# The context's transfer cut in two: columns and context first, weights after

**Profile.** The page is one execution under the profiler, slowest core; times in us unless marked ns, Lnnn a source line. Parts: engine busy times, 40 slices in busy tenths (PEclk is TensorE's granted clock), DMA queues, the critical chain, the costliest instruction groups (busy, mean ns, idle before and its releaser), DMA issues.

```text
span 203.7 us, 3548 instructions; the slowest of 8 cores (202.1 to 203.7 us)
## 1 busy us (share of the span) xinstructions
PE 185.1 (91%) x1305; PEld 143.3 (70%) x1305; DVE 147.7 (72%) x233; ACT 133.9 (66%) x324; POOL 115.3 (57%) x130
## 2 busy tenths in 40 slices
PE   7686999979989999999999999999889999989994
PEld 5555757967978787898988776666565578466573
DVE  3277379899999899999999648963796445585522
ACT  3364699992799999999979424345486234584171
POOL 1569069979999989999999832300233020062020
PEclk9999999999999999999999999999999999999999
DMA  5390299999340004000000000000000000000001
GB/s 129 64 249 30 46 272 283 342 355 340 136 134 0 0 0 154 3 2 3 0 0 3 0 0 0 3 2 0 0 0 3 2 3 0 0 0 0 3 0 52
DMA packets 2802, 13.30 MB, mean 65 GB/s; under 512 B 330, under 2 KB 994, under 8 KB 2530
## 3 DMA queue, kind: packets, MB, share of 16 engines
q1 hardware_dynamic: 2786, 13.09, 21.3%
HBM read 12.80 MB, written 0.29 MB: 64 GB/s over the span
## 4 chain that ended last, share of the span: by engine, by line
PE 58%; DVE 19%; ACT 11%; DMA 4%; POOL 3%; issue 3%; SPq 0%; DVEq 0%; ACTq 0%; POOLq 0%
PE ps L999 10%; PE ps L1018 9%; DVE state L1519 7%; DMA inproj_sb<-inproj_dram 4%; PE ps L1244 3%; ACT soft_region L664 2%; DVE xc_region L1476 2%; PE ps L892 2%; PE ps L1319 2%; ACT delta_region L720 2%; PE ps L1366 2%; PE ps L1102 2%; PE ps L987 2%; PE ps L959 2%; DVE stats_sb L1606 2%
## 5 line engine op out<-in xcount | busy, mean ns | idle before, releaser
L464 POOL TENSOR_TENSOR ro_region<-state,b_region 128x1024 f32<-128x1024 f32 x20 | 47.3, 2372 | 1.6 <-DVE state L1519 1.2
L664 ACT ACTIVATE soft_region<-delta_region,a_neg 128x255 f32<-128x255 f32 x96 | 40.5, 521 | 0.0
L999 PE MATMUL ps<-head_sb,inject 128*128 128x128 f32 x256 | 33.9, 275 | 3.8 <-DVE state L1519 2.7
L1519 DVE TENSOR_TENSOR_SCAN state<-soft_region,ps 128x1024 f32<-128x1024 f32 x16 | 35.9, 2273 | 0.8 <-ACT soft_region L664 0.5
L999 PEld LDWEIGHTS ps<-head_sb,inject 128*128 128x128 f32 x256 | 28.6, 141 | 8.6 <-issue 5.6
L1018 PE MATMUL ps<-head_sb,ro_region 128*128 128x128 f32 x256 | 33.3, 274 | 0.0
L1018 PEld LDWEIGHTS ps<-head_sb,ro_region 128*128 128x128 f32 x256 | 28.5, 141 | 2.7 <-issue 2.7
L506 POOL TENSOR_TENSOR x_sb<-x_sb,rows 128x512 f32<-128x512 f32 x4 | 5.2, 1295 | 33.4 <-DVE ro_region L1599 19.2
L452 POOL TENSOR_SCALAR inject<-inproj_sb,bt 128x512 f32<-128x512 f32 x34 | 23.1, 694 | 0.1
L1519 DVE TENSOR_TENSOR_SCAN soft_region<-soft_region,ps 128x1024 f32<-128x1024 f32 x8 | 18.1, 2267 | 1.4 <-ACT soft_region L664 1.4
L595 ACT ACTIVATE inject<-inproj_sb,bt 128x512 f32<-128x512 f32 x28 | 18.9, 738 | 0.0
(11 more groups left out here) (287 smaller groups left out, 353.5 us busy)
## 6 DMA issues: line engine op xcount, KB each, us to landing
layers_sb<-layers_dram SPq DMA_DIRECT2D x1, 4072.0 KB, 30.4
context_sb<-context_dram SPq DMA_DIRECT2D x1, 2517.0 KB, 18.9
b_region<-c_scratch SPq DMA_DIRECT2D x2, 768.0 KB, 7.7
inproj_sb<-inproj_dram SPq DMA_DIRECT2D x2, 512.0 KB, 6.5
b_region<-c_scratch SPq DMA_DIRECT2D x2, 512.0 KB, 6.2
proj_sb<-proj_dram SPq DMA_DIRECT2D x2, 256.0 KB, 3.8
b_region<-c_scratch SPq DMA_DIRECT2D x2, 256.0 KB, 4.5
rows<-rows_dram SPq DMA_DIRECT2D x1, 512.0 KB, 30.0
```

The costliest lines, as they stand in the source:

```text
L464: pool.tensor_tensor(chunks(readout[:, step % RO, :]), chunks(state[step % HBUF]), c_rows[:, n:n + 1, :].broadcast_to([P, CH, SEQ]), ALU.m ...
L664: last = act.activation(chunks(decay[step % DBUF])[:, c, lo:hi], chunks(delta[d])[:, c, lo:hi], ACT.Exp, scale=a_neg[:, d, at:at + 1])
L999: last = pe.transpose(INJECT[step % 2][:, c * SEQ + t * P:c * SEQ + (t + 1) * P], inject[:, step % INJ, t * DIN + c * P:t * DIN + (c + 1) ...
L1519: dve.tensor_tensor_scan(state[step % HBUF][:, lo:hi][:, way], decay[step % DBUF][:, lo:hi][:, way], INJECT[step % 2][:, lo:hi][:, way], 0 ...
```

**Timings so far.**

| | before |
|---|---|
| time, median of 3 runs | 206.62 us (206.4 to 206.97) |
| time of the profiled execution | 205.44 us |
| its span on the slowest core (core 5) | 203.7 us |
| spans of cores 0 to 7 | 202.2, 203.1, 202.6, 203.3, 202.1, 203.7, 202.2, 202.3 us |
| start of the context's statistics (line 1560), cores 0 to 7 | 39.38, 40.36, 39.65, 40.46, 39.38, 40.88, 39.43, 39.47 us |
| VectorE's wait for the context's transfer there, cores 0 to 7 | none, 0.43, 0.24, 0.71, none, 0.69, 0.51, 0.68 us |
| busy on core 5: PE, DVE, ACT, POOL | 185.1, 147.7, 133.9, 115.3 us |

**Task.**

```python
x = x + mamba_both_ways(layernorm(x))          # dA, dBu, scan over 256 positions, 16 states, 2 directions
x = x + cross_attention(layernorm(x), ctx)     # x2 = layernorm(ctx, g, b); k = x2 @ Wk + bk; v = x2 @ Wv + bv
x = x + ternary_ffn(layernorm(x))
x = x + latent_attention(layernorm(x))
x = x + latent_cross_attention(ctx, layernorm(x), mask)
x = x + low_rank_ffn(layernorm(x))
```

**Modification.** The context's group goes in two transfers instead of one, in the same place of the same queue: the first 426 columns (`lcols` and `ctx`), and then the other 4608 (the weights). The first reports to `context_in`, for which VectorE waits in step 3; the second to a new semaphore, for which TensorE waits beside the first at `qb`.

```diff
+IN_C = NLCOLS + T * DC
...
                 if d == 0:
-                    sp.dma_start(region["context"][:, :], dram["context"]).then_inc(s["context_in"], 16)
+                    sp.dma_start(region["context"][:, 0:IN_C], dram["context"][:, 0:IN_C]).then_inc(s["context_in"], 16)
+                    sp.dma_start(region["context"][:, IN_C:], dram["context"][:, IN_C:]).then_inc(s["context_w_in"], 16)
                     sp.dma_start(region["layers"][:, :], dram["layers"]).then_inc(s["layers_in"], 16)
...
                 if name == "qb":
                     pe.wait_ge(s["context_in"], 16)
+                    pe.wait_ge(s["context_w_in"], 16)
```

More of the change, by code:

```diff
@@ L154, in chunks @@
     return ap.rearrange("p (c l) -> p c l", c=CH)
-SEMAPHORES = """x_in head_in in_x_in in_z_in proj_in_0 proj_in_1 context_in layers_in rows_in mask_in
+SEMAPHORES = """x_in head_in in_x_in in_z_in proj_in_0 proj_in_1 context_in context_w_in layers_in rows_in mask_in
     c_rows_0 c_rows_1 c_rows_2 c_stored out_stored b1_split b1_turned b1_saved
```

**Outcome.** Change in run time: -0.97%.

The kernel took 204.66 us (median of 4 executions, 204.28 to 204.89) where the kernel before took 206.56 us in the same comparison (median of 4, 206.4 to 206.97): a ratio of 0.9903, 95% interval 0.9882 to 0.9924. Timed once more, beside 19 executions of the kernel before, it took 204.69 us against 205.96 us, a ratio of 0.9934 (0.9908 to 0.9960). The kernel is faster, by 1.3 to 1.9 us.

A forecast was written before the change was run, and what follows sets the result against it. The prediction took VectorE, idle 0.69 us for the context before the scan of step 4, to bound the kernel where the change acts. Removing that wait gave 206.62 - 0.69 = 205.93 us, forecast as 205.9 us, range 205.3 to 206.6.

The forecast's parts named there:

- VectorE bounds this stretch and nothing else holds the scan: Before the scan of step 4 on core 5: VectorE idles 0.69 us for the context; TensorE and GpSimd do not hold it.
- The small piece lands near 34 us, the weights as before near 41 us: Context transfer: the 213 KB first piece lands near 34 us, ahead of VectorE; the weights about 41 us, before step 9.
- A delay at the statistics arrives whole at the end, 162.8 us later: From the statistics to the span's end: 162.8 us on cores 5 and 0, so removing the wait gains its whole length.
- The sum is 206.62 - 0.69 = 205.93 us: Whole kernel: time before, 206.62 us, less the 0.69 us by which the slowest span falls, gives 205.93 us.
- the term of 0.69 us: VectorE's wait for the context on core 5, after the readout ending about 40.2 us; its removal shortens the slowest span.
- Core 5's lag of 0.7 us on core 0 stands before the wait and stays: Ahead of the context wait: the rest of core 5's lag, 0.7 us on core 0, is not removed by the change.
- One more issue costs nothing that anyone waits for: Transfer queue: issuing a second transfer for the context adds no time that anyone waits for.
- The small piece could push the readout rows back onto GpSimd: Shared queue: 213 KB could delay the last readout rows by 0.8 us, giving 207.4 us; chance of slower 0.04.
- The range, 205.3 to 206.6 us: Whole kernel: the interval forecast for the time after the change, around 205.9 us.

**Why the prediction was right in its mechanism and wrong in its size.**

**The main cause** of the 1.3 to 1.9 us is the wait of VectorE for the whole context ahead of the context's statistics, on the path of the scan. With the two transfers kept and only the wait for both put back, the kernel took 206.55 us, the gain gone; with one transfer as before and the statistics moved behind the next scan, so that nothing waits, it took 204.91 us beside 205.93 us for the kernel before.

- *VectorE bounds this stretch and nothing else holds the scan.* Right. Without the wait the statistics follow the readout at once on all 8 cores, and on core 5 the scan of step 4 begins 0.81 us earlier.
- *The small piece lands near 34 us, the weights as before near 41 us.* Right: 34.0 and 41.0 us. The Trainium skill, page "Perfetto Trace Analysis", section "DMA Optimizations", says that splitting a transfer may let some of it start sooner, and that the whole may end sooner where the DMA engines are generally idle. Here they were busy (shares of 0.87 to 1.20 in each microsecond from 28 to 41 us on core 5), and the whole ended no sooner, at 41.0 us instead of 40.8; the gain came from what lands first.
- *A delay at the statistics arrives whole at the end, 162.8 us later.* Right on the cores at full clock: 162.8 us after the change too. It missed what a long wait can add: with the wait for both pieces put back, core 0 waited 1.63 us, TensorE stood idle for 2.38 us, its clock then fell from 2.4 to 1.2 GHz, and the rest took 163.5 us, 0.7 us more. With TensorE given products to work off meanwhile, a wait of 1.96 us was followed by the usual 162.8 us.
- *The sum is 206.62 - 0.69 = 205.93 us.* This step failed: the term of 0.69 us, where 1.3 to 1.9 us were measured. It took the wait of one traced execution off the median of other executions. The trace came from an execution of 205.44 us; taken off that, 0.69 us give 204.75 us, and the kernel took 204.66 (that this agrees to 0.1 us is partly luck, as its executions spread from 204.28 to 204.89 us). Over 48 later executions the kernel before has a median of 205.95 us, from which 0.69 us would give 205.26, still 0.6 us too much: the term was too small for a typical execution, and not only the median high. Their slowest core took 203.3 to 206.4 us; after the change it took 201.9 to 203.1 us in 13 of 14 executions, and with the statistics moved behind the next scan instead 202.8 to 203.3 us in 7 of 8. So the upper part of the spread goes with the wait, however the wait is removed. That the wait of VectorE itself was longer in those executions is likely but not shown: both traces of the kernel before are of short ones.
- *Core 5's lag of 0.7 us on core 0 stands before the wait and stays.* Right for the traces: core 5 is the slowest again, with its readout now 1.1 us behind that of core 0. Without a wait such lags spread the cores, and the slowest of 8 lies near 202.9 us.
- *One more issue costs nothing that anyone waits for.* Right: SyncE took 0.77 and 1.66 us for the two issues where the one had taken 0.72 us, and no engine that computes waits for a transfer after 25 us.
- *The small piece could push the readout rows back onto GpSimd.* Didn't happen: no instruction of GpSimd waits for a transfer between 25 and 60 us on any core, before or after.
- *The range, 205.3 to 206.6 us.* Too high and too narrow, since it held the wait for a constant of the kernel. Traces showed it at 0 to 0.94 us in short executions of the kernel before, at 1.63 us when both pieces were waited for, and at 1.96 us when TensorE was given products to work off as well.

How the gain divides into waiting and clock isn't settled. Of the 48 executions of before, the 28 in which every core had a mean granted clock of at least 0.993 of 2.4 GHz have a median of 205.54 us, and the 20 others 206.63 us, against 204.66 us after. So 0.9 us are gained even over executions without such a low clock. But a low clock may go with a long wait, as it did on the core that lost it behind 1.63 us, so the two groups may differ in both. With both pieces waited for, keeping TensorE at work during the wait cut the core records under 0.993 from 15 of 80 to 4 of 80 without a measurable fall of the time (206.44 against 206.55 us). It also stays open why the kernel before took 206.4 us or more in all 4 executions of the first comparison, when only 15 of the 48 later ones did.

**What to carry to other kernels.**

A semaphore on a bundled transfer makes the first reader wait for the last byte, so put what is read early into a piece of its own at the head, or move the reader behind work that is ready; either removed this wait. Where a wait hangs on a transfer and the time is that of the slowest of 8 cores, one trace shows one execution of many: take the wait off the time of the very execution in which it was read, and ask what the end would be if no core waited, rather than subtract it from a median of others.

**What the runs showed of the hardware.**

- The same transfer of 2517 KB took 16.7 to 19.2 us from issue to landing, depending on the core and the execution, in two traces of the same kernel. VectorE's wait for it ran from nothing to 0.94 us.
- A wait of under 2 us can cost more than its length: 1.63 us of VectorE's, with TensorE idle for 2.38 us and then at half clock, cost 0.7 us more; 1.96 us with TensorE given work cost nothing more. Mean granted clocks under 0.993 stand in 28 of 384 core records of the kernel before and in 1 of 112 after the change; all 28 belong to spans of 203.7 us or more, and none of them is in a trace.
- The length of TensorE's idle time alone doesn't decide whether the clock falls. With both pieces waited for, one core stayed at full clock behind 2.23 us of it; early in the kernel, waiting for the input weights, one core of the kernel after went to half clock behind 1.89 us, and in the run that gave TensorE work during the later wait one did so behind 1.44 us.
